# Placing a batch's aggregated statistics with a maximum over one element instead of a copy

## The diff under test

The copy of `gcur` into the batch's place in `gagg` becomes a `tensor_reduce` with the operation max over a last axis of one element: each of the two numbers is the maximum of itself alone. The source, the destination, the types (float32), the engine, the place in the program and the semaphores are the same.

```diff
@@ -852,7 +852,7 @@
                 hold(dve, gst_up, stats_until("dve", last, b, NG - 1))
                 dve.bn_aggr(gcur[:, slot, :], gst[:, slot, 0:len(by_vector(last)), :]).then_inc(gcur_up, 1)
                 dve.wait_ge(gcur_up, b + 1)
-                dve.tensor_copy(gagg[:, bass.ds(b, 1), :].rearrange("p a s -> p (a s)"), gcur[:, slot, :]).then_inc(gagg_up, 1)
+                dve.tensor_reduce(gagg[:, bass.ds(b, 1), :].rearrange("p a s -> p (a s)"), gcur[:, slot, :].unsqueeze(2), AX.X, ALU.max).then_inc(gagg_up, 1)
```

## What the kernel has to compute

```python
def _L1_xattn_ref(xyz, feat, W, b, gamma, beta):
    idx = bknn(xyz[:, 0:2, :], K)                       # 32 nearest of 512 points, for each point
    g = jnp.take_along_axis(feat, idx_flat[:, None, :], axis=2)
    ...
    x = jnp.einsum('bnkf,gf->bnkg', g, W) + b
    mean = jnp.mean(x, axis=(0, 2), keepdims=True)      # over all batches, points and neighbours
    var = jnp.var(x, axis=(0, 2), keepdims=True)
    xn = (x - mean) * jax.lax.rsqrt(var + BN_EPS)
    x = jax.nn.relu(gamma[None, :, None] * xn + beta[None, :, None])
    return jnp.max(x.reshape(B, F, N, K), axis=-1)
...
x = x + _L0_xattn_ref(_layernorm(x), ctx_4096, ...)
x = x + _L0_attn_ref(_layernorm(x), ...)
x = x + _L0_ffn_ref(_layernorm(x), ...)
x = x + _L1_xattn_ref(ctx_4096, _layernorm(x), ...)
x = x + _L1_attn_ref(_layernorm(x), ...)
x = x + _L1_ffn_ref(_layernorm(x), ...)
```

## Where the time went without the edit

| | |
|---|---|
| time, median of 3 runs | 856.55 us (843.73 to 892.54) |
| time of the profiled execution | 847.56 us |
| its span | 845.6 us |
| VectorE (DVE) busy | 775.4 us, 92% |
| ScalarE (ACT) busy | 665.8 us, 79% |
| TensorE (PE) busy | 633.0 us, 75% |
| GpSimd (POOL) busy | 456.5 us, 54% |
| chain that ended last, by engine | DVE 58%, ACT 14%, PE 13%, issue 9% |
| mean granted TensorE clock | 0.864 of full speed |

### One profiled run, no edit

One profiled execution on the slowest core, in us unless ns is written; L12 is line 12 of the kernel. 1 busy time (PEld: TensorE's weight loads), 2 busy tenths in 40 slices (PEclk: granted clock), 3 DMA queues, 4 the chain that ended last, 5 costly groups with the idle time before them and its releaser, 6 DMA issues.

```text
span 845.6 us, 19922 instructions
## 1 busy us (share of the span) xinstructions
PE 633.0 (75%) x7375; PEld 277.8 (33%) x7375; DVE 775.4 (92%) x1724; ACT 665.8 (79%) x774; POOL 456.5 (54%) x266
## 2 busy tenths in 40 slices
PE   1586669776868718787876877788777877999688
PEld 0222223544533303233322323333333333444243
DVE  7979999898864999999999999999999999999863
ACT  3899984423399919898998989899898996999811
POOL 3000016010369957999999899899988980000000
PEclk9976668656779968999999899999988898999979
DMA  6344452003150502240504224050522405740001
GB/s 226 103 149 158 147 167 99 3 2 125 76 205 7 207 0 108 102 200 9 208 16 192 115 95 200 8 208 2 206 101 107 205 3 215 271 199 8 26 1 50
DMA packets 20059, 95.80 MB, mean 113 GB/s; under 512 B 7573, under 2 KB 12705, under 8 KB 15882
## 3 DMA queue, kind: packets, MB, share of 16 engines
q1 hardware_dynamic: 19978, 94.59, 29.0%
HBM read 90.13 MB, written 2.88 MB: 110 GB/s over the span
## 4 chain that ended last, share of the span: by engine, by line
DVE 58%; ACT 14%; PE 13%; issue 9%; DMA 2%; DVEq 1%; SPq 1%; POOL 1%; ACTq 0%; POOLq 0%
DVE idx L670 14%; DVE val L665 13%; DVE left L667 11%; ACT hot L1093 7%; DVE xnT L848 6%; PE psG L1423 5%; DVE gagg L855 4%; ACT junk L1132 4%; PE psG L1466 4%; DVE gst L845 3%; DMA pts_dram<-hot 1%; DVE st L615 1%; SPq L348 1%; POOL hot L565 1%; PE psK L1195 1%
## 5 line engine op out<-in xcount | busy, mean ns | idle before, releaser
L1423 PE MATMUL psG<-hot,fcur 128*32 128x512 bf16 x6144 | 387.7, 406 | 119.0 <-ACT hot L1093 104.3
L565 POOL TENSOR_SCALAR hot<-spread,stepb 128x2048 uint8<-128x2048 f16 x216 | 422.9, 1985 | 45.8 <-PE psG L1423 30.6
L1093 ACT ACTIVATE hot<-spread,stepb 128x2048 uint8<-128x2048 f16 x200 | 388.5, 1999 | 0.0
L1423 PEld LDWEIGHTS psG<-hot,fcur 128*32 128x32 bf16 x6144 | 163.8, 101 | 341.3 <-ACT hot L1093 116.3
L670 DVE FIND_INDEX8 idx<-val,key 128x8 uint32<-128x512 f32 x256 | 170.3, 680 | 0.0
L665 DVE MAX8 val<-left 128x8 f32<-128x512 f32 x192 | 122.2, 676 | 0.0
L848 DVE TENSOR_REDUCE xnT<-psG 128x512 f32 (+1 forms) x128 | 86.2, 674 | 20.6 <-ACT junk L1132 20.6
L667 DVE MATCH_REPLACE8 left<-val,left 128x512 f32<-128x512 f32 x128 | 85.3, 672 | 0.0
L1195 PE MATMUL psK<-pts 4*128 4x512 f32 x128 | 70.5, 674 | 18.2 <-DMA pts<-pts_dram 18.2
L835 DVE TENSOR_SCALAR hot<-spread,pos 128x2048 bf16<-128x2048 f16 x96 | 66.2, 746 | 0.1
L526 POOL COPY spread<-wkv 128x512 f32<-128x512 f32 x1 | 0.6, 611 | 113.3 <-DMA hot<-in_L_attn_Wo 113.3
(11 more groups left out here) (256 smaller groups left out, 620.9 us busy)
## 6 DMA issues: line engine op xcount, KB each, us to landing
spread<-idx_dram SPq DMA_DIRECT2D x16, 4096.0 KB, 11.8
spread<-in_ctx SPq DMA_DIRECT2D x16, 1024.0 KB, 4.8
fcur<-feat SPq DMA_DIRECT2D x16, 96.0 KB, 12.8
x<-in_x SPq DMA_DIRECT2D x1, 1024.0 KB, 5.4
hot<-in_L_attn_Wo SPq DMA_DIRECT2D x1, 1024.0 KB
hot<-in_L_attn_mask SPq DMA_DIRECT2D x1, 1024.0 KB, 5.5
hot<-in_L_attn_weight SPq DMA_DIRECT2D x1, 1024.0 KB, 7.7
key<-max_dram SPq DMA_DIRECT2D x16, 64.0 KB, 2.0
```

The lines of the kernel that those rows point to most:

```text
L565: pool.tensor_scalar(low_bytes(i % 2, m), spread[:, slot, RG * D * i:RG * D * (i + 1)], SAT, stepb[:, m:m + 1], ALU.mult, ALU.add).then_in ...
L1093: act.activation(low_bytes(i % 2, m), spread[:, slot, RG * D * i:RG * D * (i + 1)], ACT.Identity, bias=stepb[:, m:m + 1], scale=SAT).then_ ...
L1423: mm = pe.matmul(psG[F * j:F * j + F, i % 4, :], fcur[:, slot, part, m, :], hot[:, i % 2, m, D * j:D * j + D], start=(part == 0 and m == O ...
```

## Measured

Faster: a run takes 3.9% less time than it did.

The kernel after takes 811.26 us (median of 4 runs, 809.72 to 813.7). The ratio to the kernel before is 0.9613, with a 95% interval of 0.9569 to 0.9657: 3.9% faster. It compares the fast runs of both kernels alone, which for the kernel before were two of four, at 843.73 and 844.63 us. The profiled execution took 813.7 us, with a span of 811.8 us; before the span was 845.6 us, so the two traces differ by 33.8 us.

What follows compares the result with a forecast made beforehand. The prediction took VectorE to bound the kernel from 285.6 to about 714 us. Copies were to give 21.6 + 13, together 34 us, of which 28 us come back: 847.6 - 28 = 819.6 us, predicted as 819 us, range 808 to 832 us.

Steps and rivals of the forecast that it cites:

- VectorE bounds the stretch: From 285.6 to about 714 us VectorE was said to be the bound, busy nearly all of each batch's 37 us.
- The copy waits for a moment in which GpSimd is idle: The sixteen VectorE copies, 37.8 us in all, were read as waiting for GpSimd to be idle, the longest 21.8 us.
- The first copy gives 21.6 us: The first batch's copy on VectorE was to shrink from 21.8 to 0.2 us.
- The others give 13 us: The other fifteen copies on VectorE were to fall from 16.0 to 3 us, at 0.2 us each.
- About 6 us of the 34 are lost, because GpSimd and ScalarE are almost full: Of 34 us saved on VectorE, 28 us was expected back, small waits appearing between three full engines.
- The spread comes from the same wait, and should shrink: Run times before, 843.73 to 892.54 us, were said to differ by the copy's wait; that spread should shrink.
- The maximum is an instruction of the kind that does not wait: In the copy's place the maximum was to take no more than 0.25 us, without waiting for GpSimd.

## Afterwards

### Why the prediction was right

The main cause: the copy of two numbers per partition, one per batch, waited on VectorE for GpSimd. GpSimd makes one-hot blocks for some 420 us, with one instruction of 2 us after another, and of the sixteen copies the eleven beside it took 37.0 us, the five behind it 0.17 us each. One copy hung for 21.83 us, to 307.46 us, while GpSimd's row of instructions ended at 307.44 us. VectorE set the pace of that stretch, so the wait was paid almost in full. The reduction in the copy's place takes 0.155 us wherever it stands, and the time fell to 0.9613 of that before (811.26 us).

That GpSimd is what the copy waits for was shown by holding back GpSimd once rather than taking away the copy: with copies everywhere and GpSimd held back by 0.39 us beside the first one, that copy took 0.32 us instead of 21.83, and the next one, which met an unbroken row of GpSimd's instructions, took 21.36 us. With the reduction for the first batch alone, the long wait went to the second batch (21.39 us) and the time stayed (841.07 us, ratio 0.9966 [0.9925, 1.0008]). So almost nothing is gained by sparing one copy; GpSimd's next unbroken row caught the next. In all, five traces have a waiting form (copy, multiplication or two-operand maximum) beside GpSimd's blocks, 54 instructions; 53 of them end within 0.04 us of the end of a GpSimd instruction, and one took 0.17 us without a wait.

Point by point:

- "VectorE bounds the stretch": right. It was busy for 366.8 of 368.1 us from the second copy to the twelfth, and is for 353.4 of 355.8 us after.
- "The copy waits for a moment in which GpSimd is idle": right for the long copy, which ended as GpSimd came to a stand, and wrong for the ten shorter ones beside GpSimd. They ended at the end of a GpSimd instruction (one at 418.33 against 418.31 us) while GpSimd's row went on without a gap. The sum did not depend on it, since it took the copies' measured times.
- "The first copy gives 21.6 us": the stretch from the first of these instructions to the second became 21.6 us shorter (57.3 to 35.7 us).
- "The others give 13 us": the ten batches behind became 12.3 us shorter, the rest of the kernel 0.2 us. The ten copies there that ran beside GpSimd took 0.42 to 2.08 us each.
- "About 6 us of the 34 are lost, because GpSimd and ScalarE are almost full": this term was mis-sized, and it is the larger part of why the forecast, 819.6 us for the profiled execution that then took 813.7 us, was high. These sixteen instructions take 35.3 us less (37.8 to 2.5), not 34, and the span is shorter by 33.8 us, so the loss is 1.5 us. The forecast took GpSimd, at up to 37 us busy of 37 in a window, for almost full, and counted on 28 us of its 31 us of idle time. Its need per batch is 18 blocks of 1.956 us (422.5 us over 216), 35.2 us, just under the 35.6 us that lie between two of VectorE's reductions now; GpSimd was idle where TensorE released its blocks late (30.6 us), and all of that idle time is gone; it now works from its first block to its last without a gap. That TensorE was late because VectorE held it up, by way of ScalarE, is shown for the long wait and inferred for the rest.
- "The spread comes from the same wait, and should shrink": it shrank, from 843.73 to 892.54 us down to 809.72 to 813.7 us, in four executions each. The reason is shown only in part. An execution of 885.09 us, with the reduction for the first batch alone, shows in its trace one copy of 21.39 us and three of 13.7 us; the 892.54 us have no trace, and 31 further executions of the kernel before lie between 839.75 and 855.43 us. The small differences seem to have another reason: an execution of 843.04 us with multiplications has 36.3 us in these instructions, one of 850.86 us with two-operand maxima 37.4 us.
- "The maximum is an instruction of the kind that does not wait": right, but max is not what makes the kind. A maximum of two operands waits like the copy (21.77 us, kernel at ratio 1.0001), and so does a multiplication by 1.0 (21.79 us, 1.0003).

The Trainium skill (SBUF — State Buffer, Who interferes with whom) says that VectorE and GpSimd share one pair of SBUF ports under an exclusive lock; that a copy or a tensor_scalar can take it, and an instruction with two SBUF inputs contends with a GpSimd instruction that reads SBUF, while a reduction on trn2 does not. All four forms behaved so here: the longest copy, multiplication and two-operand maximum took 21.83, 21.79 and 21.77 us, the longest reduction 0.156 us, also beside GpSimd's blocks. That ports are what is fought for is the Trainium skill's word; the runs show the wait and which forms have it.

The same page of the Trainium skill has the second instruction blocked until the first one finishes. The short copies fit that. The long wait does not: the long copy hung while eleven further instructions of GpSimd started (at 285.88 us, then about every 1.954 us, to 305.42 us). What lets a copy in between two of them is open. A count of TensorE's releases against GpSimd's starts in the five traces gives a hint. Where the wait was over 21 us, three or four of GpSimd's blocks had been released and not yet begun when the copy (or the form in its place) was issued; where it was at most 2.1 us, none or one had. Once the number was four and the copy still took 0.32 us, and there GpSimd was held back. But with one block released there were also the three waits of 13.7 us, so the count does not explain all, and it was seen in the traces only and not tested.

### What to carry to other kernels

Look at the duration of every tiny VectorE instruction that runs beside a long row of GpSimd's: when its mean (here 2.4 us) is far from its minimum (0.17 us) though all have the same size, look for a wait inside it, which "busy" time hides. Where VectorE sets the pace, write such placements in a form that does not wait (here a one-source reduction), and change all of them at once, since sparing one copy only handed the wait to the next.

How much a neighbouring engine can still speed up is to be read from the sum of its instructions (18 of 1.956 us), not from its busy share in a window that the slower engine paces.

### What the runs showed of the hardware

- A VectorE copy of 128x2 numbers can be held off across eleven starts of GpSimd's instructions, for 21.8 us, without getting a turn between them. It ended when GpSimd had nothing left to start, which VectorE's own standstill brought about by way of ScalarE and TensorE. The long waits have nearly the same length each time, which fits that: 21.83, 21.36, 21.39, 21.79 and 21.77 us in five traces.
- Mostly a copy got in at the end of one GpSimd instruction, though the next followed without a gap: the ten short ones of the kernel before took 0.42 to 2.08 us.
- A kind between, 13.7 us, came three times in one execution, again ending with GpSimd's row (the first at 395.47 us, the row at 395.45 us).
- The wait is booked as VectorE's busy time. Before, the eleven copies beside GpSimd took 37.0 us where eleven of 0.17 us would take 1.9 us, so some 35 us of VectorE's 775 us busy were waits.
